# A relation layer whose stages are put one group further apart

## The edit

TensorE's `turn` is split: `spread` (the mask of equal neighbours, as a matmul) and `turn` (the transposes) each run two groups ahead of the products, and `turn` stands behind them. VectorE's statistics run three groups ahead, ScalarE's square root with them; the reciprocal and shift (`norm.scales`) stay two ahead and come first after the scans. `add_own` is split in two halves, with the weighing between them. The gathers, their ring of four buffers and GpSimd's order stay as they are.

```diff
@@ -1359,7 +1359,6 @@
                                   ALU.subtract).then_inc(x_ready, 1)
                 dve.wait_ge(x_ready, t.g + 1)
                 norm.statistics(dve, t.g, t.slot(2), x[:, b, :, :])
-                norm.scales(dve, t.g, t.slot(2))
 
             def weigh(t):
                 dve.wait_ge(h_ready, t.g + 1)
@@ -1369,14 +1368,13 @@
                                             None, ALU.mult)
                 ins.then_inc(weighted, 1)
 
-            def add_own(t):
-                if t.g == NG - C.LATER:
+            def add_own(t, c):
+                if t.g == NG - C.LATER and c == 0:
                     dve.wait_ge(C.own_in, 16 * C.NT)
-                for c in range(2):
-                    i = t.g * G + 2 * c
-                    dve.wait_ge(o_mm, t.g * 2 + c + 1)
-                    dve.tensor_tensor(C.x_own[:, i:i + 2, :], C.x_own[:, i:i + 2, :], p_o[c][:, :, :], ALU.add) \
-                       .then_inc(rows_ready, 1)
+                i = t.g * G + 2 * c
+                dve.wait_ge(o_mm, t.g * 2 + c + 1)
+                dve.tensor_tensor(C.x_own[:, i:i + 2, :], C.x_own[:, i:i + 2, :], p_o[c][:, :, :], ALU.add) \
+                   .then_inc(rows_ready, 1)
 
             dve.memset(run[:, 1, :, GE - 1], 0.0).then_inc(run_ready, 2)
             dve.tensor_copy(ident_b[:, :], K["ident"][0:TE, 0:TE]).then_inc(flag_ready, 1)
@@ -1385,7 +1383,9 @@
             dve.wait_ge(late_ready, 1)
             for t in steps[0:2]:
                 statistics(t)
+                norm.scales(dve, t.g, t.slot(2))
                 weigh(t)
+            statistics(steps[2])
             dve.wait_ge(rec_d_in, 16)
             dve.tensor_copy(flag_d[:, :], V["rec"][:, :, D_SAME]).then_inc(flag_ready, 1)
             dve.tensor_copy(V["at_src"][:, :], V["rec"][:, :, D_AT_SRC])
@@ -1399,15 +1399,20 @@
                     dve.tensor_tensor_scan(run[:, b, c, :], same[:, b, :], p_t[b][c][:, 0:GE],
                                            run[:, 1 - b, c, GE - 1:GE], ALU.mult, ALU.add).then_inc(run_ready, 1)
                 if t.ahead(2).exists():
-                    statistics(t.ahead(2))
-                add_own(t)
+                    norm.scales(dve, t.ahead(2).g, b)
+                if t.ahead(3).exists():
+                    statistics(t.ahead(3))
+                add_own(t, 0)
                 if t.ahead(2).exists():
                     weigh(t.ahead(2))
+                add_own(t, 1)
 
         @block.scalar
         def _(act):
-            def prepare(t):
+            def root(t):
                 norm.root(act, t.g, t.slot(2))
+
+            def rows(t):
                 if t.g >= 2:
                     act.wait_ge(turned, t.g - 1)
                 norm.rows_out(act, t.g, t.slot(2), h[:, t.slot(2), :, :], x[:, t.slot(RB), :, :]).then_inc(h_ready, 1)
@@ -1418,23 +1423,24 @@
                     act.wait_ge(run_ready, (t.g - 2) * 2 + 4)
                 act.copy(same[:, t.slot(2), :], p_s[:, 0:GE]).then_inc(same_ready, 1)
 
-            prepare(steps[0])
-            mask(steps[0])
-            prepare(steps[1])
+            for t in steps[0:2]:
+                root(t)
+                rows(t)
+                mask(t)
+            root(steps[2])
             for t in steps:
-                if t.ahead(1).exists():
-                    mask(t.ahead(1))
                 if t.ahead(2).exists():
-                    prepare(t.ahead(2))
+                    mask(t.ahead(2))
+                    rows(t.ahead(2))
+                if t.ahead(3).exists():
+                    root(t.ahead(3))
                 act.wait_ge(same_d_mm, t.g + 1)
                 at = t.g * TD * TE
                 act.copy(K["same"][:, at:at + TD * TE], p_d[:, 0:TD * TE]).then_inc(same_d_ready, 1)
 
         @block.tensor
         def _(pe):
-            def turn(t):
-
-                b = t.slot(2)
+            def spread(t):
                 if t.g >= 1:
                     pe.wait_ge(same_ready, t.g)
                 for j in range(G):
@@ -1442,6 +1448,9 @@
                     mm = pe.matmul(p_s[:, j * TE:(j + 1) * TE], C.rec[:, i, C_SAME:C_SAME + 1].to_broadcast([TE, P]),
                                    K["ident"][0:TE, 0:TE], start=True, stop=True)
                 mm.then_inc(same_mm, 1)
+
+            def turn(t):
+                b = t.slot(2)
                 pe.wait_ge(weighted, t.g + 1)
                 if t.g >= 2:
                     pe.wait_ge(run_ready, (t.g - 2) * 2 + 4)
@@ -1451,12 +1460,14 @@
                                           K["ident"][0:TE, 0:TE])
                 mm.then_inc(turned, 1)
 
-            turn(steps[0])
+            for t in steps[0:2]:
+                spread(t)
+                turn(t)
             pe.wait_ge(w_in, 16)
             pe.wait_ge(flag_ready, 2)
             for t in steps:
-                if t.ahead(1).exists():
-                    turn(t.ahead(1))
+                if t.ahead(2).exists():
+                    spread(t.ahead(2))
                 pe.wait_ge(run_ready, t.g * 2 + 4)
                 for c in range(2):
                     if t.g >= 1:
@@ -1467,6 +1478,8 @@
                             mm = pe.matmul(p_o[c][:, jj, :], run[:, t.slot(2), k, j * TE:(j + 1) * TE], w[:, k, :],
                                            start=(k == 0), stop=(k == DC - 1))
                     mm.then_inc(o_mm, 1)
+                if t.ahead(2).exists():
+                    turn(t.ahead(2))
                 if t.g >= 1:
                     pe.wait_ge(same_d_ready, t.g)
                 for jj in range(TD):
```

## What the kernel has to compute

```python
def _L1_gnn_ref(x, edge_index, rel, weight, bias, alpha):
    w = alpha[rel, 0]
    support = x @ weight
    row, col = (edge_index[0], edge_index[1])
    out = jax.ops.segment_sum(w[:, None] * support[col], row, num_segments=x.shape[0])
    out = out + jax.ops.segment_sum(w[:, None] * support[row], col, num_segments=x.shape[0])
    return out + bias
...
h = jnp.maximum(_layernorm(x, axis=-1), 0.0)
x = x + _L1_gnn_ref(h, edge_index, edge_type_11, L1_gnn_weight, L1_gnn_bias, L1_gnn_alpha)
```

## Where the time went without the edit

| | us |
|---|---|
| time, median of three runs (1691.13 to 1702.02) | 1696.23 |
| time of the profiled execution | 1691.14 |
| span of the profiled execution | 1689.2 |
| first scan of the relation layer begins | 922.84 |
| its last scan begins | 1114.21 |
| its last add to own rows begins | 1120.42 |

### Profiler output for the unedited kernel

How to read it: one execution, slowest core, us unless ns; L and a number is a source line. 1 busy time by engine, 2 the same in 40 slices (tenths; PEclk the granted TensorE clock), 3 DMA queues, 4 the chain that set the end, 5 groups by cost and what they waited for, 6 DMA issues and landing times. The chain is left out here.

```text
span 1689.2 us, 17933 instructions
## 1 busy us (share of the span) xinstructions
PE 1265.2 (75%) x4950; PEld 862.3 (51%) x4950; DVE 946.6 (56%) x2573; ACT 560.3 (33%) x1109; POOL 972.9 (58%) x742
## 2 busy tenths in 40 slices
PE   5994992999979999999993676734657656626564
PEld 3763771666656666666662565532223322326453
DVE  6866874344454444444434787733665665734686
ACT  2431431333323333333331233313444444226410
POOL 7308655878047852888826876428856543246176
PEclk8996996999989999999995888876877877757765
DMA  8975324355434467666623444323323332222133
GB/s 269 265 214 124 64 33 108 102 151 151 137 99 140 136 147 160 200 184 188 186 90 100 124 119 113 102 72 91 108 74 86 99 86 60 68 58 69 41 111 90
DMA packets 153638, 203.53 MB, mean 120 GB/s; under 512 B 70598, under 2 KB 108175, under 8 KB 153574
## 3 DMA queue, kind: packets, MB, share of 16 engines
q1 hardware_dynamic: 70932, 136.44, 26.1%
q0 software_dynamic: 80128, 60.07, 16.7%
q10 hardware_dynamic: 2514, 6.30, 1.1%
HBM read 107.04 MB, written 98.25 MB: 122 GB/s over the span
## 5 line engine op out<-in xcount | busy, mean ns | idle before, releaser
L1246 PE MATMUL nn_p_o<-nn_w,nn_hid 128*128 128x256 f32 x1248 | 281.5, 384 | 10.9 <-ACT nn_hid L1179 10.9
L1228 PE MATMUL nn_p_h<-nn_h_t,nn_w 128*128 128x512 f32 (+1 forms) x640 | 278.9, 589 | 0.9 <-DVE nn_h_t L1140 0.9
L1246 PEld LDWEIGHTS nn_p_o<-nn_w,nn_hid 128*128 128x128 f32 x1248 | 235.6, 191 | 49.4 <-issue 18.0
L1228 PEld LDWEIGHTS nn_p_h<-nn_h_t,nn_w 128*128 128x128 f32 x640 | 121.6, 192 | 135.4 <-issue 133.1
L348 POOL DMA_INDIRECT rec_by_node<-rc_rec,rc_rank x80 | 99.5, 1244 | 92.0 <-DVE rc_rank L341 59.4
L1331 POOL DMA_INDIRECT rl_x<-agg,so_peer x80 | 105.9, 1323 | 56.5 <-issue 56.5
L1648 POOL DMA_INDIRECT out_x<-al_spare,so_put x60 | 75.4, 1257 | 107.9 <-issue 64.6
L1155 DVE TENSOR_TENSOR nn_x<-nn_x,nn_p_o 128x512 f32<-128x512 f32 x80 | 54.9, 688 | 146.3 <-PE nn_p_o L1246 141.3
L643 POOL DMA_INDIRECT agg<-em_rows,em_put_idx x40 | 85.2, 2129 | 89.3 <-issue 81.5
L155 ACT ACTIVATE nn_std<-nn_mean_var,eps_col 128x4 f32<-128x4 f32 x40 | 11.9, 297 | 359.3 <-DVE nn_mean_var L150 359.3
L277 POOL DMA_INDIRECT rc_got<-node_table,rc_idx x80 | 109.9, 1374 | 27.0 <-issue 26.0
(11 more groups left out here) (292 smaller groups left out, 2577.1 us busy)
## 6 DMA issues: line engine op xcount, KB each, us to landing
agg<-nn_x SPq DMA_DIRECT2D x5, 4000.0 KB, 52.5
nn_x<-in_x SPq DMA_DIRECT2D x39, 512.0 KB, 5.3
nn_agg<-agg SPq DMA_DIRECT2D x39, 512.0 KB, 7.0
agg<-nn_x SPq DMA_DIRECT2D x39, 512.0 KB
out_x<-nn_x SPq DMA_DIRECT2D x39, 512.0 KB
x_by_record<-so_x_own SPq DMA_DIRECT2D x20, 500.0 KB
al_spare<-x_by_record SPq DMA_DIRECT2D x20, 375.0 KB
em_ef_t<-in_edge_attr_t ACTq DMA_DIRECT2D x10, 500.0 KB, 9.8
```

What stands on the lines that cost most here:

```text
L1228: mm = pe.matmul(p_h[k][:, 0:n], w1[:, c, k * P:(k + 1) * P], h_t[:, b, c, 0:n], start=(c == 0), stop=(c == DC - 1))
L1246: mm = pe.matmul(p_o[c][:, jj, :], hid[:, b, k, j * P:(j + 1) * P], w2[:, k, :], start=(k == 0), stop=(k == HC - 1))
```

## Measured

Run time went down by 0.53%.

The changed kernel took 1689.86 us, the median of ten runs (1679.9 to 1695.23), against 1696.48 us before (1691.13 to 1708.24). The ratio is 0.9947, with a 95% interval from 0.9922 to 0.9972: about 6.6 us faster, in the middle of the predicted range of 1681 to 1700 us. The profiled execution of the changed kernel (1695.23 us) is the slowest of its ten, so the layer is better read by its own starts than by the span. From the layer's first load to its last scan it was 1114.21 - 896.60 = 217.6 us before and is 1112.07 - 898.12 = 214.0 us now.

A forecast was written before the change was run, and what follows sets the result against it. The gathers' ring was to bound the kernel: 8.8 us to the last gather, 4.2 landing and 5.7 VectorE, 18.7 us for two passes, 9.35 each. With a later start, about 5 us saved: 1691 us, range 1681 to 1700.

The forecast's parts named there:

- The old ring: Before the change, products, second add, weighing and scans wait for each other on VectorE and TensorE: 10.1 us a pass.
- The new ring: Second add, store, gathers, landing, then VectorE's pass without scans until group t+2's second add: 18.7 us for two passes.
- the landing: Time for gathered rows to arrive after the last gather behind the store: 4.2 us more, the median.
- strongest way to slower: Landings nearer the 8.3 us maximum than the median: at 6.5 us, a 10.5 us pass and about 1708 us in all.
- The start: Rows of group 4, behind the gathers of own rows, needed in pass 1 instead of 2; scan of group 2 at 954.
- VectorE's own work: VectorE's work in each pass, 8.1 us busy or 8.5 us with gaps; about 1678 us if landings come in time.
- The end: After 15 passes, two light ones of about 8 and 6.8 us bring the last scan to 1109 instead of 1114.

## Looking back

### Why the prediction came out right, and where it was off

**The main cause.** The change was forecast to save about 5 us and saved 6.6. Before, the products, the adds, the weighing and the scans formed a ring: each pass, the work on one of the 20 groups, waited for the one before it. This ring was indeed taken apart; but statistics three groups ahead need their gathered rows a pass earlier, and GpSimd issues those gathers behind a store that waits for the latest adds. VectorE waited 39.1 us for gathered rows in the changed kernel, against 8.2 us before. With GpSimd's store of a group put one group later in its order, and nothing else touched, the changed kernel took 1668.3 us instead of 1689.9, and its pass 7.9 us instead of 9.69. So this wait for rows, set by GpSimd's order, is why so little was gained.

**The old ring.** The prediction held that before the change a pass of 10.1 us was set by VectorE and TensorE waiting for each other, and not by gathers. Right: the kernel before, with that store one group later and the eight gathers of the nodes' own rows moved to the end, stayed at 10.2 us a pass and 1691.3 us. With both of these moves on both sides, the change brings 1691.3 to 1657.7 us, 33.6 us.

**The new ring, right in kind, wrong in the landing.** The forecast said that the wait for gathered rows closes a new ring, over two passes. It was put as 8.8 us from the second add to the end of the last gather's issue, 4.2 us to land, and 5.7 us of VectorE, for two passes: 9.35 us each. The measured pass was 9.69 us. The landing was mis-sized twice, in opposite directions.

- The landing was counted from the end of the gather instruction, but the profile counts it from its start. In the kernel before, one gather began at 942.46 and its rows released VectorE at 948.30, which is 5.84 us, the longest landing (5.8) that the tile's view gives for the two gathers begun between 940 and 943. The sum thus held the 1.28 us of the instruction twice. Without it, it is 17.4 us for two passes, 8.7 us each. The changed kernel with SyncE's row stores moved behind the last pass measured 8.62, and one turn of the ring in its trace shows 8.57, 2.83 and 5.55 us for the three terms.
- The landing was taken at its median in the kernel before. Beside SyncE's stores of 500 KB landings went up to 9.5 us in the changed kernel; with those stores moved away, the longest was 5.7 us. By these two traces this costs (9.69 - 8.62) x 15 = 16 us over 15 passes. Most of it falls in the second half of the layer, where short and long passes alternate: a pass took 9.0 us up to the scan of group 9 and 10.3 us behind it. The forecast had named long landings as its strongest way to slower, but had given it a small chance and no cause.

**The start.** Rows of group 4, behind the gathers of own rows, were forecast to be waited for in pass 1 and to put the scan of group 2 at 954. It began at 953.07, after a wait of 9.86 us. But a start is not a loss that can be taken back by itself: with those eight gathers moved to the end and the store left where it was, the kernel took 1702.0 us, slower by 12 us than the changed one, since passes then came in pairs, 8 to 9 us and 11.5 to 15.6 us (11.0 on average): after a short pass SyncE's next store goes out just ahead of the last gather and delays its landing. With the store one group later as well it took 1657.7 us, against 1668.3 with the store alone.

**VectorE's own work.** It was put at 8.5 us a pass with gaps; where no wait was left a pass took 7.9 us. The 8.1 us read from the busy share of the kernel before contained weighing at a mean of 410 ns for each tile, which took 347 ns with the store one group later.

**The end.** The last scan was put 5 us earlier; counted from the layer's first load it came 3.7 us earlier. That the sum came out so close is in part luck: the 1.28 us counted twice (0.64 us a pass, an estimate of 9.6 us over 15 passes) stood in for a contention of 16 us that it did not contain. Most of the rest was made up at the ends: from the first load the scan of group 2 came 2.4 us sooner than forecast, and the last two passes took 13.6 us instead of 14.8.

### What to carry to other kernels

Moving a consumer one stage ahead also moves the deadline of its loads: follow the queue that issues them back to what that queue waits for, and close the ring. If a load stands behind a store that waits for the newest results, a deeper pipeline on the other engines turns into a wait for data; here the place of one store in the issuing engine's order was worth about 20 us more. Check at which end of an instruction a view begins to count, and take a landing's time under the traffic that the faster schedule will have, not at its median.

### What the runs showed of the hardware

A gather that GpSimd begins while VectorE subtracts two operands from the on-chip memory is held up. In the changed kernel the subtraction at 957.18 ended at 958.41, and the gather begun at 957.29 took 2.26 us in place of 1.28, to 959.55. The subtraction at 966.14 and the gather at 966.77 do the same (967.37 and 968.52): each such gather ends 1.15 us after the subtraction, nearly the length of a whole gather. A gather begun before the subtraction is not held (974.14, 1.28 us, beside the subtraction at 974.71, 1.22 us). The Trainium skill, "SBUF — State Buffer", section "Who interferes with whom", states that a VectorE instruction with two SBUF inputs contends with a GpSimd instruction that reads SBUF; the trace agrees, if a gather's reading of its indices counts as that. The hold-up makes a turn of the ring longer by up to 1.0 us. VectorE's weighing shows a delay the other way: in the kernel before it took 1.57 us at 954.43, just behind a gather begun at 954.10, and 1.13 us at 1004.51, with none beside it. What delays it is not shown.

Gathers and row stores go through different queues (q0 and q1 in the profile), and the stores still delay the gathers: with the stores away the median landing is 4.0 us and the longest 5.7, with them 4.4 and 9.5. The Trainium skill, "DMA: Bandwidth & Descriptors", section "Queues, rings and completion order", has each DMA engine take turns between its queues packet by packet. The longer landings agree with shared engines; whose turn it was is not seen in these traces.

TensorE's clock rose with the shorter passes. The windows view, from 960 to 1040 us, first of the kernel before, then of the changed one, then of the changed one with the store one group later (busy us of PE, PEld, DVE, ACT and POOL, then granted clock, DMA share, GB/s):

```profile
960.00:1040.00 80.00, 57.92 (x275) 46.89 (x274) 65.69 (x154) 25.49 (x56) 57.54 (x45) 0.84 0.44 121
```

```profile
960.00:1040.00 80.00, 58.62 (x310) 49.76 (x309) 67.81 (x166) 28.89 (x63) 59.23 (x45) 0.91 0.46 124
```

```profile
960.00:1040.00 80.00, 59.47 (x346) 49.41 (x345) 77.82 (x194) 32.87 (x72) 64.44 (x52) 1.00 0.52 145
```

The granted clock was 0.84 in the kernel before and 0.91 in the changed one, means between the 1.2 and the 2.4 GHz level, and 1.00, the 2.4 GHz level throughout, with the store one group later. VectorE was busy for 65.69, 67.81 and 77.82 of the 80 us. The mean product went from 481 to 394 and 385 ns. Before, TensorE waited for the weighing and then for the scans in each pass, up to 4.7 us at a time. The forecast left this out. How much of the shorter pass comes from the faster products is not separated here.
